# A transformer block on one core: three eighths of the input normalisation moved from VectorE to GpSimd, and the V and QK projections of TensorE rolled into a loop

**Trace summary.** The page is one execution under the profiler, slowest core; times in us unless marked ns, Lnnn a source line. Parts: engine busy times, 40 slices in busy tenths (PEclk is TensorE's granted clock), DMA queues, the critical chain, the costliest instruction groups (busy, mean ns, idle before and its releaser), DMA issues.

```text
span 1673.6 us, 20937 instructions
## 1 busy us (share of the span) xinstructions
PE 1651.5 (99%) x7672; PEld 1373.1 (82%) x7672; DVE 1113.2 (67%) x1625; ACT 636.6 (38%) x1149; POOL 484.1 (29%) x409
## 2 busy tenths in 40 slices
PE   7999999999999999999999999999999999999998
PEld 6788888888878888888888888888888888888887
DVE  7975677877866666665556777855555555654676
ACT  3232444446533333333346644332232333344551
POOL 3431553554154545444211102511221111200003
PEclk9999999999999999999999999999999999999999
DMA  8461663567564545464579765844444454487772
GB/s 317 170 233 58 207 202 123 179 200 247 188 221 145 170 145 172 155 207 161 185 238 332 234 202 190 269 139 145 138 138 146 152 167 147 141 284 249 225 258 101
DMA packets 161716, 317.13 MB, mean 189 GB/s; under 512 B 13008, under 2 KB 41808, under 8 KB 158672
## 3 DMA queue, kind: packets, MB, share of 16 engines
q1 hardware_dynamic: 161616, 315.82, 56.4%
HBM read 212.21 MB, written 103.56 MB: 189 GB/s over the span
## 4 chain that ended last, share of the span: by engine, by line
PE 90%; DVE 6%; DMA 1%; issue 1%; ACT 1%; POOL 1%; DVEq 0%; SPq 0%; ACTq 0%; POOLq 0%
PE ps L343 27%; PE ps L345 27%; PE ps L344 27%; PE ps L1944 4%; PE ps L1840 3%; PE ps L1945 2%; PE ps L1889 1%; DVE norm_x_stats L1293 1%; DVE xt_f L1341 1%; DVE y_all L1760 1%; DMA tt<-wgt_dram 1%; DVE xn_t L1312 0%; PE ps L1890 0%; DVE slots L1312 0%; DVE xc L1312 0%
## 5 line engine op out<-in xcount | busy, mean ns | idle before, releaser
L1312 DVE TENSOR_TENSOR slots<-w_raw,slots 128x512 fp32r<-128x512 f32 x500 | 405.6, 833 | 266.6 <-ACT slots L1117 266.2
L1117 ACT CAST slots<-w_raw 128x512 fp32r<-128x512 f32 x504 | 302.1, 621 | 467.5 <-PE ps L345 458.3
L343 PE MATMUL ps<-xc,slots 128*128 128x512 f32 x1208 | 471.1, 390 | 1.8 <-DVE u L1636 1.7
L345 PE MATMUL ps<-xc,slots 128*128 128x512 f32 x1208 | 470.2, 389 | 0.0
L344 PE MATMUL ps<-xc,slots 128*128 128x512 f32 x1208 | 470.0, 389 | 0.0
L343 PEld LDWEIGHTS ps<-xc,slots 128*128 128x128 f32 x1208 | 226.8, 188 | 49.2 <-DVE u L1636 2.1
L345 PEld LDWEIGHTS ps<-xc,slots 128*128 128x128 f32 x1208 | 226.8, 188 | 47.1
L344 PEld LDWEIGHTS ps<-xc,slots 128*128 128x128 f32 x1208 | 226.8, 188 | 47.0
L345 PE MATMUL ps<-slots 128*128 128x512 f32 x572 | 222.6, 389 | 0.0
L343 PE MATMUL ps<-slots 128*128 128x512 f32 x572 | 222.6, 389 | 0.0
L344 PE MATMUL ps<-slots 128*128 128x512 f32 x572 | 222.5, 389 | 0.0
(11 more groups left out here) (189 smaller groups left out, 2389.5 us busy)
## 6 DMA issues: line engine op xcount, KB each, us to landing
w_raw<-hsp_dram SPq DMA_DIRECT2D x154, 256.0 KB, 3.9
hsp_dram<-hs SPq DMA_DIRECT2D x20, 1792.0 KB, 8.3
w_raw<-wffn SPq DMA_DIRECT2D x134, 256.0 KB, 3.7
w_raw<-wffn SPq DMA_DIRECT2D x56, 512.0 KB, 6.2
w_raw<-wdt_dram SPq DMA_DIRECT2D x88, 256.0 KB, 3.9
wgt_dram<-tt SPq DMA_DIRECT2D x21, 1024.0 KB, 8.3
w_raw<-wgt_dram SPq DMA_DIRECT2D x84, 256.0 KB, 2.8
xc_raw<-xq_dram SPq DMA_DIRECT2D x9, 1024.0 KB, 5.8
```

The costliest lines, as they stand in the source:

```text
L343: pe.matmul(dst, stat(HIGH), mov(HIGH), start=first, stop=False, skip_group_check=reread)
L345: return pe.matmul(dst, stat(LOW), mov(HIGH), start=False, stop=last, skip_group_check=reread)
L1117: act.copy(operand(n, HIGH), source(n)).then_inc(w_high, 1)
L1312: return dve.tensor_tensor(dst, src, high.bitcast(F32), ALU.subtract)
```

**Timings so far.**

- time, median of 3: 1676.77 us (1675.49 to 1676.87)
- profiled execution: 1675.49 us, its span 1673.6 us
- PE busy: 1651.5 us (99%), 7672 matmuls
- DVE busy: 1113.2 us (67%)
- ACT busy: 636.6 us (38%)
- POOL busy: 484.1 us (29%)
- granted clock of PE: 0.999

**Task.**

```
def reference(x, Wqkv, bqkv, Wo, bo, W_gate, W_up, W_down):   # x: 1 x 2048 x 1024, float32
    x = x + _layernorm(attn(_layernorm(x)))    # one head, d = 256, softmax over 2048 keys
    x = x + _layernorm(ffn(_layernorm(x)))     # F = 2752: (silu(x @ Wg.T) * (x @ Wu.T)) @ Wd.T
    return x

def _layernorm(x, axis=-1, eps=1e-05):
    m = jnp.mean(x, axis=axis, keepdims=True)
    v = jnp.var(x, axis=axis, keepdims=True)
    return (x - m) / jnp.sqrt(v + eps)
```

**Modification.**

- POOL centres and scales chunks 5 to 7 of each transposed block (`POOL_K` = 3, `norm_share`), with semaphores of its own; DVE does chunks 0 to 4 (`DVE_K` = 5). ACT waits for all five of DVE ahead of a block's first copy, and for POOL's three ahead of the second.
- `norm_share` stands ahead of POOL's rstd of the block after. POOL's wait for `xt_low` ahead of its first `down_sums` goes.
- `EARLY` is 4 instead of 5: four weight sets go through `wd_first`, and each later one moves one iteration on.
- SP: statistics of block 1 are stored between the two loads of its transposed input; one wait for a weight store moves from before to after the loads of block 3.
- PE: the three rounds of V and QK are one loop, with waits against a register's value; V's wait for `v_summed` is replaced in it by a wait for the first `centre` of the next block.
- DVE: at the start, the first row tile is normalised (`x_normed(0, 0)`) behind the statistics of the second (`x_moments(1)`), which wait for its load, and no longer ahead of them.

```diff
+POOL_K = 3
+DVE_K = KC - POOL_K
-EARLY = 5
+EARLY = 4
@@ sync
             def block_normed(b):
-                sp.wait_ge(xt_normed, b * KC)
+                sp.wait_ge(xt_normed, b * DVE_K)
+                sp.wait_ge(xt_normed_pool, b * POOL_K)
...
             load_transposed(1, 0)
+            store_stats(1)
             load_transposed(1, 1)
-            store_stats(1)
             load_norm_rows(1)
             load_wd(0)
             for b in range(2, BLOCKS):
                 if b == BLOCKS - 1:
-                    next_early(0)
+                    store_wdt(0)
+                    wdt_landed(0)
+                    load_wd(1)
                 store_stats(b)
-                if b == BLOCKS - 1:
-                    next_early(1)
                 block_normed(b - 1)
                 load_norm_rows(b)
...
-            next_early(2)
+            store_wdt(1)
+            wdt_landed(1)
+            load_wd(2)
             block_normed(BLOCKS - 1)
...
@@ gpsimd
+            def norm_share(b):
+                pool.wait_ge(xt_loaded, b * 32)
+                pool.wait_ge(norm_rows_loaded, b * 16)
+                for j in range(POOL_K):
+                    k = DVE_K + j
+                    pool.tensor_tensor(xt_f32[:, k, :], xt_f32[:, k, :], norm_rows[:, 0, :],
+                                       ALU.subtract).then_inc(xt_centred_pool, 1)
+                for j in range(POOL_K):
+                    k = DVE_K + j
+                    pool.wait_ge(xt_centred_pool, b * POOL_K + (j + 1 - POOL_K))
+                    pool.tensor_tensor(xt_f32[:, k, :], xt_f32[:, k, :], norm_rows[:, 1, :],
+                                       ALU.mult).then_inc(xt_normed_pool, 1)
...
             for b in range(1, BLOCKS - 1):
+                norm_share(b)
                 for i in range(TPB):
                     rstd(norm_x, b * TPB + (TPB + i), i)
-                if b == 1:
-                    pool.wait_ge(xt_low, 2 * 2 * TPB)
                 down_sums(b - 1)
+            norm_share(BLOCKS - 1)
             for k in range(2, EARLY + 2):
                 down_sums(k)
@@ scalar
-                act.wait_ge(xt_normed, b * KC + KC // 2)
+                act.wait_ge(xt_normed, b * DVE_K + DVE_K)
                 for i in range(TPB):
                     xt_piece(b * TPB + i, i, 0)
                     if i == 0:
-                        act.wait_ge(xt_normed, b * KC + KC)
+                        act.wait_ge(xt_normed_pool, b * POOL_K + POOL_K)
                     xt_piece(b * TPB + i, i, 1)
@@ vector
-                for k in range(1, KC):
+                for k in range(1, DVE_K):
                     centre(b + 1, k)
-                for k in range(KC):
+                for k in range(DVE_K):
                     scale(b + 1, k)
...
+            x_moments(1)
             x_normed(0, 0)
-            x_moments(1)
             x_moments(2)
@@ tensor
-                if b > 0:
+                if type(b) is int:
                     pe.wait_ge(v_summed, (b - 1) * TPB + i + 1)
+                elif i == 0:
+                    pe.wait_ge(xt_centred, b * DVE_K + 1)
...
-            pe.wait_ge(wv_low, KD)
-            for b in range(BLOCKS - 1):
+            with pe.Fori(0, BLOCKS - 1) as b:
+                pe.wait_ge(wv_low, KD)
                 for i in range(TPB):
                     project_v(b, i)
                 qk(b + 1)
```

More of the change, by code:

```diff
@@ L298, in transformer_block @@
     xt_centred, xt_normed, v_halfway = sem("xt_centred"), sem("xt_normed"), sem("v_halfway")
+    xt_centred_pool, xt_normed_pool = sem("xt_centred_pool"), sem("xt_normed_pool")
     qk_ready, q_copied, k_high, k_low = sem("qk_ready"), sem("q_copied"), sem("k_high"), sem("k_low")
@@ L456, in store_wdt @@
                 sp.dma_start(wdt_dram[:, k, :, :].rearrange("q p n -> p q n"), wd_of(k)).then_inc(wdt_stored, 16)
[L458 to L462, removed]
             load_wqkv(0)
@@ L489, in _ @@
                     load_transposed(b, h)
-            next_early(2)
+            store_wdt(1)
+            wdt_landed(1)
+            load_wd(2)
             block_normed(BLOCKS - 1)
             sp.dma_start(wo_raw[:], wo[:, :, :]).then_inc(wo_loaded, 16)
-            next_early(3)
-            next_early(4)
+            store_wdt(2)
+            wdt_landed(2)
+            load_wd(3)
+            store_wdt(3)
+            wdt_landed(3)
             sp.wait_ge(v_low, TILES)
@@ L1338, in scale @@
             def scale(b, k):
-                dve.wait_ge(xt_centred, b * KC + (k + 1 - KC))
+                dve.wait_ge(xt_centred, b * DVE_K + (k + 1 - DVE_K))
                 dve.tensor_tensor(xt_f32[:, k, :], xt_f32[:, k, :], norm_rows[:, 1, :],
@@ L1850, in xt_group, with qk_piece @@
                 transposes(4 + 2 * (i % 2) + g, 4 * g, x_tile[:, i, :], 4).then_inc(xt_ready, 1)
-            def qk_piece(m, b=0):
-                if b > 0 and m >= KD:
+            def qk_piece(m, b=None):
+                if b is not None and m >= KD:
                     pe.wait_ge(k_low, b * KD + (m + 1 - 2 * KD))
```

**Forecast.** TensorE, full from about 30 us but for two waits (3.3 us together), sets the pace. Start 0.7, delays in blocks 1 and 2 together 2.5, loop 0.5 us sum to 3.7 us: 1680.4 us, range 1676.4 to 1685.0 us.

**Effect.** Change in run time: +0.52%.

| | before | after |
|---|---|---|
| time, median | 1676.72 us (6 runs, 1675.49 to 1677.37) | 1685.32 us (6 runs, 1684.72 to 1686.33) |
| ratio to before | | 1.0052, 95% interval 1.0042 to 1.0063 |
| profiled execution, its span | 1675.49 us, 1673.6 us | 1686.11 us, 1684.0 us |
| granted clock of TensorE, mean | 0.999 | 0.996 |

The change costs 8.6 us.

The account below looks back on a forecast made before the run.

Parts of the forecast that it names:

- What bounds the stage: Projection stage: TensorE is full from about 30 us but for two waits for VectorE's low halves, 3.3 us together.
- The start: At the start, normalising the first tile now stands behind the second tile's landing and adds its 0.68 us.
- Shared normalising in block 1: Block 1: VectorE and GpSimd mostly take turns, so centring and scaling take 12 us, against 9.8 us before.
- TensorE restarts about 2 us later: Block 1: because shared centring and scaling take longer, TensorE goes on about 2 us later.
- the relief for block 2: Block 2: weight differences start behind GpSimd's share, so norming gets shorter by 1 to 2 us.
- Late statistics and rows for block 2: Rows land at about 68 us, block 2 starts 4 us later; shorter norming hides half, most is the first delay again.
- TensorE's loop: TensorE's loop over the rounds adds jumps and register waits, guessed at 0.5 us, which no row shows.
- The strongest way to the other side: GpSimd slips into VectorE's gaps, both waits vanish, loop and start are free: 1673.6 us; chance of faster 0.06.

**Why the prediction was right on the direction and too low on the size.**

The main cause of the 8.6 us is that VectorE's operations on 128x512 float32 tiles in SBUF are slowed by GpSimd's on such tiles beside them. A centre operation took 1.63 us instead of 0.61 us, and eight low halves 9.18 us instead of 5.09 us. GpSimd took over six operations of VectorE in each block, which had cost 0.61 us each alone, and the ten that were left took longer than the sixteen had. Measured as differences of medians to the kernel before: with the share undone and the weight differences of block 1 behind the low halves again, 0.9 us are left; with the share as changed and the weight differences behind the low halves in both blocks, 4.8 us; with the whole change, 8.6 us. On this path the share itself costs 3.9 us, the weight differences beside the low halves 3.8 us, and everything else 0.9 us; the intervals of the three kernels do not overlap (0.9996 to 1.0016, 1.0019 to 1.0038 and 1.0042 to 1.0063 of the kernel before), but each figure is uncertain by up to about 2 us, and what TensorE's clock lost is inside them.

The wait that the change takes away is not the whole of the 3.8 us. Put back alone, as it was before, for block 1, it left 8.0 us: the share had also made the weight differences of block 2 later, and they ran beside the low halves there (9.27 us). In the kernel before they had run beside the scale operations of block 2.

**What bounds the stage: right.** It was said that TensorE is full but for two waits, together 3.3 us, for VectorE's low halves, and that little is to be won. Behind the stage the kernels differ by 0.2 us (10.4 us of span, 10.6 us at the end of the stage).

**The start: right.** Normalising the first tile behind the second tile's statistics was put at 0.68 us. TensorE was 0.59 us later at the end of Q and K of block 0.

**Shared normalising in block 1: right in size.** Both engines taking turns was forecast to give 12 us instead of 9.8 us for centring and scaling. It took 12.7 us instead of 9.9 us. The Trainium skill ("SBUF — State Buffer", section "Who interferes with whom") says that VectorE and GpSimd share one pair of SBUF ports under an exclusive lock, and that a VectorE instruction with two SBUF inputs contends with a GpSimd instruction that reads SBUF. By that rule two such streams take turns and do not add their rates, and the traces agree that they slow each other: 1.63 us for a centre operation beside GpSimd, 0.61 us alone, and a like slowing of scale operations when the two engines work on tiles that have nothing to do with each other (9.29 us for eight instead of 4.91 us). One operation of each together took about 1.65 us, less than the 1.9 us that the two take alone (0.61 and 1.29 us), so the turns are not strictly one behind the other.

**"TensorE restarts about 2 us later": this step failed.** It restarted 9.0 us later (62.81 instead of 53.83 us): the norm rows came 1.4 us later, centring and scaling took 2.8 us longer, VectorE idled 0.7 us for ACT's first copy, and the low halves took 4.1 us longer. The forecast had the start (in the 1.4 us) and the 2.8 us, and stopped at the end of normalising. It had noted that the weight differences move behind the share and counted only the relief for block 2; it did not ask what VectorE does at the new time. In block 1 the weight differences had waited for the low halves, and the change takes that wait away: they ran from 55.85 us on, and the low halves took 9.18 instead of 5.09 us. That is 4.1 us that no term held. With the weight differences held back until the low halves are written, in both blocks, the kernel took 3.8 us less than the whole change (4.8 instead of 8.6 us above before). Taking that one wait out of the kernel before, and changing nothing else, cost 4.7 us.

**No term for TensorE's clock: missed.** Behind the 9.7 us wait the granted clock was 0.50 until about 68.7 us, and 2.8 us were lost in the trace. With 36 extra matmuls put into the wait the clock stayed at 1.00, and the stage ended 2.5 us earlier in the trace. How much of the 8.6 us is the clock's stays open: a fall was also seen behind a wait of 2.1 us with the share undone, and the median with matmuls in the wait lay only 1 us nearer to before, with intervals that overlap. The Trainium skill ("TensorE: Matmul & The Clock Gate", section "What's actually happening") says that the throttled clock is the default and that activity releases it; the run with matmuls in the wait agrees, as the clock stayed at 1.00 where without them it was 0.50.

**Late statistics and rows for block 2: the rows were late as forecast, but held nobody up.** It was forecast that the rows for the statistics of the next block land at about 68 us, that VectorE's work on block 2 so starts 4 us later, and that part of this shows at TensorE. The load was issued at 59.62 us and took 9.0 us, so the rows were there at 68.6 us. VectorE began on them at 72.57 instead of 64.47 us, 8 us later and 4 us behind their landing, because it had to finish the V tiles of block 0 first, which come behind the late restart:

```profile
71.94 0.42 DVE L1329 TENSOR_TENSOR v<-v_sum,v 128x256 f32 x1 [0.70 <-ACT v L1044]
72.57 4.85 DVE L1310 BATCH_NORM_STATS2 norm_x_stats<-x_rows 128x6 f32<-128x512 f32 x8 [0.21 <-issue]
```

TensorE was later still, and its second wait of 1.2 us vanished. The two delays are one chain, and only the first shows.

**TensorE's loop: guessed at 0.5 us, which no row supported; it costs nothing seen.** The last matmul of one round and the first of the next start 0.22 us apart (87.27 and 87.49 us). What was missed instead is its new wait for the first centre operation, 0.7 us ahead of V of block 0, as VectorE had the norm rows 1.4 us later (40.81 instead of 39.37 us). Their load was issued 1.2 us earlier (33.79 instead of 34.96 us), but took 6.9 us instead of 4.3 us. Half of the transposed input, issued at 32.72 us, now moves beside it; that this causes the longer load was not tried alone.

**The strongest way to the other side**, GpSimd in VectorE's gaps and both waits gone, did not come (its 1673.6 us is 0.1 us too high for 3.3 us less than 1676.8 us): with three eighths of the normalising moved and the weight differences held back in both blocks, the first wait was 5.4 us against 2.1 us before.

Together: the forecast of 3.7 us had the start and the normalising about right, and lacked the 4.1 us of the low halves and the clock behind the wait. That it lay no further from 8.6 us is in part luck, as the 0.5 us for the loop and what it gave to late rows cost nothing that the traces show.

**What to carry to other kernels.**

Before work goes from VectorE to GpSimd, look for a stretch of the trace in which both work on SBUF tiles and read what an operation costs there; with 1.63 us beside GpSimd against 0.61 us alone, six of sixteen operations moved made the chain longer. Then follow GpSimd's whole queue: what stood behind the moved work runs later, and meets other operations of VectorE, so a wait that seems idle (here 8.9 us of GpSimd before its first weight differences) may be what keeps the two apart. Give such a wait a price by taking it out alone (4.7 us here), and look at every block: put back for one block only, it moved most of the loss to the next.

**What the runs showed of the hardware that was not expected.**

The clock of TensorE did not follow the length of the last wait alone. Behind a wait of 2.1 us it stayed at 1.00 in the kernel before (matmuls 0.23 us apart from 54.17 us on), and fell to 0.50 in the kernel with the share undone, where seven matmuls came 0.43 us apart. It fell behind a wait of 2.2 us in block 2 of the kernel with one wait put back, too. So a short wait cost about 1.4 us more (7 x 0.2 us) in one trace and nothing in another; what decides is not shown, with one trace of each kernel.

Who loses when VectorE and GpSimd meet is not always the same. Where they met in blocks 1 and 2, in every kernel, GpSimd was slowed by a quarter to a third (1.62 us instead of 1.29 us for a weight difference, 1.7 us for a scale operation), while VectorE's operations beside it took more than twice as long. In block 3 of the kernel before it was the other way round: eight scale operations of VectorE ran at their full pace, and a weight difference that fell among them took 4.00 us instead of 1.29 us:

```profile
104.44 4.90 DVE L1341 TENSOR_TENSOR xt_f<-xt_f,norm_rows 128x512 f32<-128x512 f32 x8
...
106.49 4.00 POOL L806 TENSOR_TENSOR wd_first<-wd_first 128x512 f32<-128x512 f32 x1 [9.48 <-DMA wd_first<-wffn]
```

The same operation took 3.21 us in the kernel with the share undone, and 4.95 us in the kernel before without the one wait. What decides between the two patterns no run here shows. In the changed kernel VectorE was the one to lose in block 3 as well (five centre operations in 8.57 us).
